# Router experts of a six-layer kernel: the gate and up bias fetched per block and added by VectorE, in place of a bias product on TensorE

## The chip, the cores and the metric

The kernel runs on 1 core of a Trainium2 chip. The metric is the device time of one execution in microseconds (us); less is better.

## What is computed

Six residual layers follow each other on a tensor x of 4 sequences x 256 tokens x 256 channels, each closed by a layer norm: an attention with a triangular solve, experts chosen by token id, experts chosen by a router, a retention, a recurrence and a mixture of experts. The change is in the third, the router experts (16 experts, 4 for each token):

```python
def _L0_ffn_ref(hidden_states, router_weight, router_bias, gate_up_proj, gate_up_proj_bias, down_proj, down_proj_bias):
    ...
    gate_up = jnp.einsum('th,ehd->etd', x, gate_up_proj) + gate_up_proj_bias[:, None, :]
    gate = gate_up[..., ::2]
    up = gate_up[..., 1::2]
    gate = jnp.minimum(gate, LIMIT)
    up = jnp.clip(up, -LIMIT, LIMIT)
    glu = gate * jax.nn.sigmoid(gate * ALPHA)
    out = jnp.einsum('etd,edh->eth', (up + 1.0) * glu, down_proj) + down_proj_bias[:, None, :]
    out = out * router_scores.T[:, :, None]
    out = out.sum(axis=0)
```

## The kernel before, in words

**The layer ahead** (layer0_experts_by_token_in) also prepares the routing. Its function prepare (lines 1045 to 1057) adds 1 to the up half of the bias, `gub` (16 experts x 512), and splits `gub` into three bf16 parts on VectorE. SyncE waits for them and sends them to three partitions of `bias3` with three transfers (lines 989 to 991). Each token's row of 273 values (its 256 channels, its number, 16 scores) is scattered by GpSimd to the DRAM tensor `rows_x`, sorted by expert. `table` holds, for each of 47 blocks of 128 sorted rows, the first row and the expert.

**The layer of the change** (layer0_experts_by_router_in, from line 1283) runs over 47 blocks j of 128 rows, unrolled. For each block:

- SyncE (lines 1319 to 1328) reads the block's first row from `table` and issues the load of `xb` (128 x 273 values, one of XS = 10 buffers). For j >= 10 it first waits until the sum of block j - 10 is written and its buffer is read. Completion counts in x_in[j % 5], 16 a transfer. Right after block 10's load it issues the ten loads for the retention layer (g["retention"][1], lines 1526 to 1535): three weights, `xpos`, `decay`, `average`, and four loads of single elements.
- TensorE: turn(j) transposes `xb` (line 1446); project(j) forms 128 x 512 gate and up values in PSUM bank j % 2: first a bf16 product of 3 rows of ones with the three parts of the expert's bias (line 1454), then two fp32 products (line 1456, two recorded products each, so four a block); turn_hidden(j) transposes the hidden values (line 1467); down(j) is the second product (line 1477, four recorded a block).
- ScalarE: copy of the turned rows (line 1341), glu(j) of the gate half out of PSUM (line 1347), weigh(j) with the row's score (line 1355).
- VectorE: clip of the up half out of PSUM into `uc` (line 1392), copy of the turned hidden values of block j - 1 (line 1380), the product `hid` (line 1397).
- GpSimd: adds the weighed rows to one of two DRAM sums by token, with an indirect transfer (line 1433); before block j it waits until that of block j - 2 has landed.

The order on TensorE is written out by hand: project(j), turn_hidden(j - 1), turn(j + 2), down(j - 2). VectorE's order in block j is clip(j), copy of turned hidden (j - 1), hid(j). ScalarE's is glu(j), copy(j + 2), weigh(j - 2). After the last block the sums are read back, added and normalized.

Of the kernel before, what the change touches and what calls it, by code (L numbers as in the profile page):

```python
# [21 lines left out]
P = 128  # L22
# [106 lines left out]
def build(nc, io, consts, out, debug=None):  # L129
    with ExitStack() as ctx:  # L130
        def sb(name, shape, dt=F32):
            return ctx.enter_context(nc.sbuf_tensor(name, shape, dt))
# [812 lines left out]
def layer0_experts_by_token_in(nc, io, bank, g, sb, sem, dram):  # L945
# [6 lines left out]
    rw, rb, gub, ranker, steps, resets, small_in = (rd[n] for n in ("rw", "rb", "gub", "ranker", "steps", "resets", "small_in"))  # L952
    bias3, cast, row, token, scattered, table = (rd[n] for n in ("bias3", "cast", "row", "token", "scattered", "table"))
    ctx_n = sb("ctx_n", [P, E, TB, C])
# [11 lines left out]
    spare = ctx_n[:].rearrange("p e t c -> p (e t c)")  # L966
    gsplit = spare[0:R, 0:3 * C].bitcast(BF16).rearrange("p (n c) -> p n c", n=3)
    grest = spare[0:R, 3 * C:5 * C]
    before, used = (spare[:, BLOCKS * R * i:BLOCKS * R * (i + 1)].rearrange("p (j e) -> p j e", e=R) for i in range(2))
# [13 lines left out]
    with nc.Block() as block:  # L983
        @block.sync
        def _(sp):
            sp.dma_start(ctx_n[:], io["ctx_2048"].rearrange("e (t p) c -> p e t c", p=P)).then_inc(ctx_in, 16)
            sp.dma_start(ids, io["itok_BxS_13_99985"].rearrange("(a b) t -> a (b t)", a=1).broadcast_to([P, NB * T])).then_inc(ctx_in, 16)
            g["routed"][1](sp)
            sp.wait_ge(split_s, 4)
            for n in range(3):  # L990
                sp.dma_start(bias3[n:n + 1, :].rearrange("a (e c) -> a e c", e=R), gsplit[:, n, :]).then_inc(small_in, 16)

# [30 lines left out]
        def _(dve):  # L1023
# [21 lines left out]
            def prepare():  # L1045
                dve.wait_ge(small_in, 16 * 7)
                route(nc.vector.tensor_scalar(gub[:, 1:2 * C:2], gub[:, 1:2 * C:2], 1.0, None, ALU.add))
                nc.vector.tensor_copy(cast[:], ranker[:]).then_inc(split_s, 1)
                nc.vector.memset(seen[:, 0], 0.0)
                nc.vector.memset(ones16[:], 1.0)  # L1050
                nc.vector.tensor_copy(row[:, :, C:C + 1].bitcast(I32), token[:].rearrange("p (n a) -> p n a", a=1))
                nc.vector.tensor_copy(gsplit[:, 0], gub[:]).then_inc(split_s, 1)
                dve.wait_ge(split_s, 2)
                route(nc.vector.tensor_tensor(grest, gub[:], gsplit[:, 0], ALU.subtract))
                nc.vector.tensor_copy(gsplit[:, 1], grest).then_inc(split_s, 1)
                dve.wait_ge(split_s, 3)
                nc.vector.tensor_tensor(gsplit[:, 2], grest, gsplit[:, 1], ALU.subtract).then_inc(split_s, 1)

# [48 lines left out]
            def tabulate():  # L1107
# [5 lines left out]
                route(nc.vector.tensor_tensor_scan(ends[:], ones16[:], blocks[:], 0.0, ALU.mult, ALU.add))  # L1113
                dve.wait_ge(small_in, 16 * 10)
                number = steps[:, 208:208 + BLOCKS * R].rearrange("p (j e) -> p j e", e=R)
# [132 lines left out]
def routed_inputs(io, consts, sb, sem, dram):  # L1248
# [5 lines left out]
        "resets": sb("resets", [P, NB * TB * E]), "ranker": sb("ranker", [P, 2 * P]), "steps": sb("steps", [P, 208 + BLOCKS * E]),  # L1254
        "token": sb("token", [P, NT], I32), "row": sb("row", [P, NT, WIDE]), "bias3": sb("bias3", [3, E * 2 * F], BF16),
        "cast": sb("cast", [P, 2 * P], BF16), "table": sb("table", [P, 2, BLOCKS], I32),
# [26 lines left out]
def layer0_experts_by_router_in(nc, io, consts, bank, g, sb, sem, dram):  # L1283
# [4 lines left out]
    NT = NB * TB  # L1288
    XS, XI, YS = 10, 5, 4
    ident, xn, xt, neg_half, passed = (g[n] for n in ("ident", "xn", "xt", "neg_half", "passed"))  # L1290
    rd = g["routed"][0]
    bd, row, bias3, cast, table, wgu, wd, w_in, small_in, scattered = (
        rd[n] for n in ("bd", "row", "bias3", "cast", "table", "wgu", "wd", "w_in", "small_in", "scattered"))
    gu_flat = wgu[:].rearrange("p e k n -> p (e k n)")
# [5 lines left out]
    y = sb("yw", [P, NT, C])  # L1300
    ones3 = cast[0:3, P:2 * P]
    score_t = sb("score_t", [E, NT * P])
# [6 lines left out]
    part_in = [sem(f"part_in_{n}") for n in range(NB)]  # L1309
    xt_psum, xt_s, gu_psum, gs_s, uc_s, hid_s, ht_psum, ht_s, d_psum, y_s = (  # L1310
        sem(n) for n in ("xt_psum", "xt_s", "gu_psum", "gs_s", "uc_s", "hid_s", "ht_psum", "ht_s", "d_psum", "y_s"))
    st_psum, st_s, base_s, link_s = (sem(n) for n in ("st_psum", "st_s", "base_s", "link_s"))
    ADDS = [(BLOCKS + 1) // 2, BLOCKS // 2]

    with nc.Block() as block:
        @block.sync
        def _(sp):
            sp.wait_ge(scattered, 16 * NT * 4)
            for j in range(BLOCKS):
                at = sp.value_load(table[0:1, 0, j:j + 1], min_val=0, max_val=ROWS - P)  # L1320
                if j >= XS:
                    sp.wait_ge(added[j % 2], 16 * ((j - XS) // 2 + 1))
                    sp.wait_ge(xt_psum, j - XS + 1)
                if j >= XI:
                    sp.wait_ge(x_in[j % XI], 16 * (j // XI))
                sp.dma_start(xb[:, j % XS, :], g["rows_x"][bass.ds(at, P), :]).then_inc(x_in[j % XI], 16)
                if j == XS:
                    g["retention"][1](sp)
            for s in range(2):
                sp.wait_ge(added[s], 16 * ADDS[s])  # L1330
            for b in range(NB):
                for s in range(2):
                    sp.dma_start(part[s][:, b], g["sums"][s][b * T:b * T + T].rearrange("(t p) c -> p t c", p=P)).then_inc(part_in[b], 16)

        @block.scalar
        def _(act):
# [6 lines left out]
            def glu(j):  # L1343
                act.wait_ge(uc_s, j + 1)
                if j >= 2:
                    act.wait_ge(hid_s, j - 1)
                nc.scalar.activation(gs[:, j % 2], bank(j % 2)[:, 0:2 * F:2], ACT.Gelu_apprx_sigmoid).then_inc(gs_s, 1)  # L1347

            def weigh(j):
                e = act.value_load(table[0:1, 1, j:j + 1], min_val=0, max_val=E - 1)  # L1350
                act.wait_ge(d_psum, j + 1)
                if j >= YS:
                    act.wait_ge(added[j % 2], 16 * ((j - YS) // 2 + 1))
                act.wait_ge(x_in[j % XI], 16 * (j // XI + 1))
                nc.scalar.activation(y[:, j % YS], bank(6 + j % 2)[:, 0:C], ACT.Copy,  # L1355
                                     scale=xb[:, j % XS, bass.ds(e + (C + 1), 1)]).then_inc(y_s, 1)
# [18 lines left out]
        def _(dve):  # L1375
# [11 lines left out]
            for j in range(BLOCKS):  # L1387
                dve.wait_ge(gu_psum, j + 1)
                if j >= 2:
                    dve.wait_ge(hid_s, j - 1)  # L1390
                    dve.wait_ge(ht_psum, j - 1)
                nc.vector.tensor_scalar(uc[:, j % 2], bank(j % 2)[:, 1:2 * F:2], 1.0 - LIMIT, 1.0 + LIMIT, ALU.max, ALU.min).then_inc(uc_s, 1)  # L1392
                if j:
# [46 lines left out]
        def _(pe):  # L1440
            def turn(j):
                pe.wait_ge(x_in[j % XI], 16 * (j // XI + 1))
                if j >= 2:
# [5 lines left out]
            def project(j, e):  # L1449
                pe.wait_ge(xt_s, j + 1)  # L1450
                if j >= 2:
                    pe.wait_ge(gs_s, j - 1)
                    pe.wait_ge(uc_s, j - 1)
                nc.tensor.matmul(bank(j % 2), ones3, bias3[:, bass.ds(e * (2 * F), 2 * F)], start=True, stop=False)
                for k in range(CC):
                    mm = nc.tensor.matmul(bank(j % 2), xbt[:, j % 2, k, :], gu_flat[:, bass.ds(e * (4 * F) + k * 2 * F, 2 * F)],  # L1456
                                          start=False, stop=(k == CC - 1))
                mm.then_inc(gu_psum, 1)
# [27 lines left out]
            for b in range(NB):  # L1486
                for t in (2 * b, 2 * b + 1):
                    mm = nc.tensor.matmul(bank(4 + b)[:, t % 2 * C:t % 2 * C + C], score_t[:, t * P:t * P + P], bd[:], start=True, stop=True)
                mm.then_inc(st_psum, 1)
            pe.wait_ge(small_in, 16 * 10)  # L1490
            for j in range(2):
                turn(j)
            es = []
            for j in range(BLOCKS):
                es.append(pe.value_load(table[0:1, 1, j:j + 1], min_val=0, max_val=E - 1))
                project(j, es[j])
                if j:
                    turn_hidden(j - 1)
                if j + 2 < BLOCKS:
                    turn(j + 2)  # L1500
                if j >= 2:
                    down(j - 2, es[j - 2])
            turn_hidden(BLOCKS - 1)
            for j in range(BLOCKS - 2, BLOCKS):
# [598 lines left out]
```

## Time and profile before

| | us |
|---|---|
| median of 3 runs | 1044.86 |
| the runs | 1041.34, 1044.86, 1052.36 |
| the profiled execution, its time | 1044.56 |
| its span, first to last instruction | 1042.8 |
| TensorE's first product of the 47 blocks to its last | 580.0 to 748.3 |

The span is what the profile's instructions cover; the time has 1.8 us more around it. All times of a row count from the span's start. A product's recorded end is modelled and lies behind the time at which its last column entered, so the spacing of starts, not the duration, tells what a product costs in a dense stream.

### The profile page before, as it was taken

The numbers are of one execution on the slowest core, as the hardware profiler recorded it, in microseconds if no ns is written. First come the engines' busy times: TensorE is split into PE (matmuls) and PEld (weight loads), VectorE is DVE, ScalarE is ACT, GpSimd is POOL, SyncE is SP. The second block draws the span as 40 slices with busy tenths as digits, with TensorE's granted clock in tenths as the row PEclk, the third lists the DMA queues.
The fourth block names the chain that finished last, engine by engine and source line by source line (L and its number), as shares of the span: only waits on it lengthen the run. The fifth ranks groups of instructions, "written<-read, shape, count | busy, mean of one in ns | idle before, by whom it ended". The sixth has DMA issues, their size and how long they took to land. (4 is left out here: it accounts for less than half of the span.)

```text
span 1042.8 us, 16347 instructions
## 1 busy us (share of the span) xinstructions
PE 736.1 (71%) x5441; PEld 541.7 (52%) x5441; DVE 613.3 (59%) x1698; ACT 304.8 (29%) x723; POOL 183.9 (18%) x156
## 2 busy tenths in 40 slices
PE   3576797769878988958972999999637672000195
PEld 1445686558657877846861555555325451000084
DVE  3689777747787775125773333333247876888413
ACT  1646531455138315012420233333222210100100
POOL 0202002100110000000265144444410001232201
PEclk9766656875678557567995799999959976555588
DMA  3034000610043007009522264444333000000001
GB/s 111 1 102 137 2 2 2 191 51 2 1 136 96 1 6 224 2 21 377 195 76 95 73 150 78 74 82 71 42 126 119 1 0 0 0 0 0 1 1 40
DMA packets 62224, 70.09 MB, mean 67 GB/s; under 512 B 5696, under 2 KB 56368, under 8 KB 62144
## 3 DMA queue, kind: packets, MB, share of 16 engines
q1 hardware_dynamic: 53840, 58.41, 17.9%
q0 software_dynamic: 8304, 10.64, 6.1%
q8 instruction: 47, 0.77, 0.3%
q14 instruction: 33, 0.27, 0.1%
HBM read 34.62 MB, written 34.17 MB: 66 GB/s over the span
## 5 line engine op out<-in xcount | busy, mean ns | idle before, releaser
L1456 PE MATMUL ps<-l0f_wgu,l0f_xbt 128*128 x188 | 95.0, 628 | 0.0
L1433 POOL DMA_INDIRECT sums<-l0f_yw,l0f_xb x47 | 72.8, 1549 | 114.4 <-ACT l0f_yw L1355 94.2
L1392 DVE TENSOR_SCALAR l0f_uc<-ps 128x256 f32<-128x256 f32 x47 | 19.9, 424 | 102.1 <-PE ps L1456 102.1
L807 PE MATMUL ps<-l0a_u,l0a_e_t 32*32 32x16 f32 (+2 forms) x768 | 69.9, 210 | 1.9 <-ACT l0a_u L458 1.9
L614 DVE TENSOR_TENSOR l0a_invt<-l0a_inv,l0a_low 128x110 f32<-128x110 f32 (+35 forms) x244 | 67.1, 316 | 2.1
L672 POOL COPY l0a_right<-l0a_left 128x512 bf16<-128x512 bf16 x24 | 24.1, 1048 | 237.1 <-DVE l0a_left L521 237.1
L803 PE MATMUL ps<-l0a_u,l0a_e_t 128*32 128x16 f32 x512 | 57.5, 217 | 6.4 <-ACT l0a_u L458 6.3
L807 PEld LDWEIGHTS ps<-l0a_u,l0a_e_t 32*32 32x32 f32 (+2 forms) x768 | 54.8, 141 | 9.3 <-issue 4.7
L544 DVE TENSOR_REDUCE l0a_rowmax<-ps 128x2 f32<-128x512 f32 x64 | 44.2, 691 | 23.9 <-PE ps L750 23.2
L450 ACT ACTIVATE l0a_e_nat<-ps,l0a_negmax 128x256 f32<-128x256 f32 (+1 forms) x128 | 51.8, 452 | 10.9 <-DVE l0a_negmax L550 10.8
L747 PE MATMUL ps<-l0a_masks,l0a_identb 128*128 128x256 bf16 x128 | 47.7, 373 | 10.1 <-ACT l0a_e_nat L450 8.9
L821 PE MATMUL ps<-l0a_rhs,l0a_inv_t 32*32 32x16 f32 x896 | 50.8, 206 | 4.3 <-DVE l0a_rhs L567 4.2
L470 ACT ACTIVATE l0a_e_t<-ps 128x768 f32<-128x768 f32 x64 | 47.2, 831 | 21.7 <-PE ps L782 21.7
L611 DVE TENSOR_TENSOR l0a_inv<-l0a_inv,l0a_invt 128x110 f32<-128x110 f32 (+35 forms) x244 | 53.3, 260 | 0.1
L821 PEld LDWEIGHTS ps<-l0a_rhs,l0a_inv_t 32*32 32x32 f32 x896 | 47.9, 146 | 9.6 <-issue 9.1
L458 ACT COPY l0a_u<-ps 32x128 f32<-32x128 f32 x64 | 15.7, 256 | 123.6 <-PE ps L821 123.4
L779 PE MATMUL ps<-l0a_masks,l0a_identb 128*128 128x256 bf16 x128 | 39.3, 307 | 16.5 <-DMA l0a_left_t<-l0a_nm_t 8.6
L1456 PEld LDWEIGHTS ps<-l0f_wgu,l0f_xbt 128*128 128x128 f32 x188 | 32.3, 192 | 33.9 <-issue 33.9
L803 PEld LDWEIGHTS ps<-l0a_u,l0a_e_t 128*32 128x32 f32 x512 | 42.8, 146 | 13.3 <-issue 8.7
L748 PE MATMUL ps<-l0a_right_t,l0a_left_t 96*128 96x256 bf16 x128 | 48.3, 377 | 0.0
L1477 PE MATMUL ps<-l0f_wd,l0f_hidt 128*128 x188 | 48.2, 380 | 0.0
L1347 ACT ACTIVATE l0f_gs<-ps 128x256 f32<-128x256 f32 x47 | 18.1, 385 | 99.1 <-DVE l0f_uc L1392 99.1
(362 smaller groups left out, 1664.1 us busy)
## 6 DMA issues: line engine op xcount, KB each, us to landing
rows_x<-blank SPq DMA_DIRECT2D x4, 4914.0 KB, 18.6
l0f_wgu<-in_L_ffn_gate_up_proj SPq DMA_DIRECT2D x8, 1024.0 KB, 10.7
l0f_xb<-rows_x SPq DMA_DIRECT2D x47, 136.5 KB, 2.1
l0f_wd<-in_L_ffn_down_proj SPq DMA_DIRECT2D x8, 512.0 KB, 11.5
sums<-blank SPq DMA_DIRECT2D x8, 288.0 KB, 13.7
l0f_wgu<-sums SPq DMA_DIRECT2D x8, 256.0 KB, 3.9
l1m_wv<-in_L_ffn_w_v SPq DMA_DIRECT2D x1, 2048.0 KB, 9.7
l1m_wo<-in_L_ffn_o_weights SPq DMA_DIRECT2D x1, 2048.0 KB, 15.0
```

The source lines that it names most:

```text
L450: ex = nc.scalar.activation(e_nat[:, h, lo:hi], sc[:, lo:hi], ACT.Exp, scale=0.25, bias=negmax[:, s, h:h + 1], accum_out=den[:, s, h:h + 1])
L470: nc.scalar.activation(e_t[:, k, 2 * p:2 * p + 2, :], src, ACT.Exp, scale=0.25).then_inc(e_t_s, 1)
L611: ins = nc.vector.tensor_tensor(part, part, tmp, ALU.add)
L614: ins = nc.vector.tensor_tensor(tmp, inv[:, 0:k, j:j + 1].broadcast_to([P, k, hi - lo]), col, ALU.mult)
L747: nc.tensor.matmul(dst[:, P:3 * P], identb[:], masks[:, k, :], start=True, stop=False, skip_group_check=True)
L748: nc.tensor.matmul(dst[:, 0:2 * P], left_t[0:96, k, h, P:T], right_t[0:96, h, :], start=False, stop=True, skip_group_check=True)
L803: mm = nc.tensor.matmul(dst, e_t[:, 0, h, P + Q * q:P + Q * q + Q], u1[:, 0, h, 0:D], start=True, stop=(q == 0), tile_position=(0, Q * q))
L807: mm = nc.tensor.matmul(dst, e_t[0:Q * q, 0, h, lo:lo + Q], u1[0:Q * q, t, h, 0:D], start=(t == 0), stop=True, tile_position=(0, Q * q))
L821: mm = nc.tensor.matmul(bank(SOLVE_BANK[gr])[rows, i * D:i * D + D], inv_t[rows, 1 - t, h, :], src, start=True, stop=True, tile_position=( ...
L1433: pool.indirect_dma_start(g["sums"][j % 2], at, y[:, j % YS, :], None, compute_op=ALU.add).then_inc(added[j % 2], 16)
L1456: mm = nc.tensor.matmul(bank(j % 2), xbt[:, j % 2, k, :], gu_flat[:, bass.ds(e * (4 * F) + k * 2 * F, 2 * F)], start=False, stop=(k == CC ...
L1477: mm = nc.tensor.matmul(bank(6 + j % 2)[:, 0:C], hidt[:, j % 2, k, :], wd_flat[:, bass.ds(e * (2 * C) + k * C, C)], start=(k == 0), stop=( ...
```

## The change

The three bf16 parts, their three transfers and the product of line 1454 go. `gub` (with 1 added to its up half) is written once to a DRAM tensor `bias_rows`. For each block SyncE then also loads the expert's 512 bias values to all 128 partitions (BS = 4 buffers; from block 4 on it waits for the sum z(j - 4)), behind the load of `xb(j)` and ahead of that of `xb(j + 1)`. Both transfers of a block count in the same x_in, so that turn(j) on TensorE waits for both. VectorE adds bank and bias into `z` in SBUF; clip and glu read `z`. The order on TensorE becomes project(j), turn(j + 2), down(j - 2), turn_hidden(j - 1).

```diff
+        g["bias"] = nc.dram_tensor("bias_rows", (16, 2 * C), F32, kind="Internal").ap()
...
-            sp.wait_ge(split_s, 4)
-            for n in range(3):
-                sp.dma_start(bias3[n:n + 1, :].rearrange("a (e c) -> a e c", e=R), gsplit[:, n, :]).then_inc(small_in, 16)
+            sp.wait_ge(split_s, 1)
+            sp.dma_start(g["bias"], gub[:]).then_inc(small_in, 16)
...
-                route(nc.vector.tensor_scalar(gub[:, 1:2 * C:2], gub[:, 1:2 * C:2], 1.0, None, ALU.add))
+                nc.vector.tensor_scalar(gub[:, 1:2 * C:2], gub[:, 1:2 * C:2], 1.0, None, ALU.add)
...
-                nc.vector.tensor_copy(gsplit[:, 0], gub[:]).then_inc(split_s, 1)
-                dve.wait_ge(split_s, 2)
-                route(nc.vector.tensor_tensor(grest, gub[:], gsplit[:, 0], ALU.subtract))
-                nc.vector.tensor_copy(gsplit[:, 1], grest).then_inc(split_s, 1)
-                dve.wait_ge(split_s, 3)
-                nc.vector.tensor_tensor(gsplit[:, 2], grest, gsplit[:, 1], ALU.subtract).then_inc(split_s, 1)
...
-    XS, XI, YS = 10, 5, 4
+    XS, XI, YS, BS = 10, 5, 4, 4
...
+            sp.wait_ge(small_in, 16 * 8)
             sp.wait_ge(scattered, 16 * NT * 4)
...
                 if j >= XI:
-                    sp.wait_ge(x_in[j % XI], 16 * (j // XI))
+                    sp.wait_ge(x_in[j % XI], 32 * (j // XI))
                 sp.dma_start(xb[:, j % XS, :], g["rows_x"][bass.ds(at, P), :]).then_inc(x_in[j % XI], 16)
+                e = sp.value_load(table[0:1, 1, j:j + 1], min_val=0, max_val=E - 1)
+                if j >= BS:
+                    sp.wait_ge(z_s, j - BS + 1)
+                sp.dma_start(bias[:, j % BS, :], g["bias"][bass.ds(e, 1), :].broadcast_to([P, 2 * F])).then_inc(x_in[j % XI], 16)
                 if j == XS:
                     g["retention"][1](sp)
...
             def glu(j):
-                act.wait_ge(uc_s, j + 1)
+                act.wait_ge(z_s, j + 1)
...
-                nc.scalar.activation(gs[:, j % 2], bank(j % 2)[:, 0:2 * F:2], ACT.Gelu_apprx_sigmoid).then_inc(gs_s, 1)
+                nc.scalar.activation(gs[:, j % 2], z[:, j % 2, 0:2 * F:2], ACT.Gelu_apprx_sigmoid).then_inc(gs_s, 1)
...
             for j in range(BLOCKS):
                 dve.wait_ge(gu_psum, j + 1)
+                dve.wait_ge(x_in[j % XI], 32 * (j // XI + 1))
+                if j >= 2:
+                    dve.wait_ge(gs_s, j - 1)
+                nc.vector.tensor_tensor(z[:, j % 2], bank(j % 2), bias[:, j % BS], ALU.add).then_inc(z_s, 1)
+                dve.wait_ge(z_s, j + 1)
...
-                nc.vector.tensor_scalar(uc[:, j % 2], bank(j % 2)[:, 1:2 * F:2], 1.0 - LIMIT, 1.0 + LIMIT, ALU.max, ALU.min).then_inc(uc_s, 1)
+                nc.vector.tensor_scalar(uc[:, j % 2], z[:, j % 2, 1:2 * F:2], 1.0 - LIMIT, 1.0 + LIMIT, ALU.max, ALU.min).then_inc(uc_s, 1)
...
                 if j >= 2:
-                    pe.wait_ge(gs_s, j - 1)
-                    pe.wait_ge(uc_s, j - 1)
-                nc.tensor.matmul(bank(j % 2), ones3, bias3[:, bass.ds(e * (2 * F), 2 * F)], start=True, stop=False)
+                    pe.wait_ge(z_s, j - 1)
...
-                                          start=False, stop=(k == CC - 1))
+                                          start=(k == 0), stop=(k == CC - 1))
...
                 project(j, es[j])
-                if j:
-                    turn_hidden(j - 1)
                 if j + 2 < BLOCKS:
                     turn(j + 2)
                 if j >= 2:
                     down(j - 2, es[j - 2])
+                if j:
+                    turn_hidden(j - 1)
```

## Rows read from the trace of the kernel before

**Rows 1.** Busy time by stretch: us, then busy us (count) per engine, granted clock, DMA share, GB/s
```profile
594.70:748.00 153.30, 152.92 (x564) 83.34 (x564) 51.20 (x130) 48.35 (x129) 67.89 (x44) 1.00 0.48 87
...
751.40:763.00 11.60, 0.00 (x0) 0.00 (x0) 4.38 (x11) 0.00 (x0) 2.43 (x2) 0.50 0.66 195
578.80:584.15 5.35, 5.22 (x10) 2.22 (x10) 0.69 (x1) 2.03 (x3) 0.00 (x0) 0.50 0.25 70
```

**Rows 2.** Timeline of one block, TensorE's products (PE) and weight loads (PEld): start, us
```profile
643.67 0.09 PEld L1454 LDWEIGHTS ps<-l0f_bias,l0f_cast 3*128 3x128 bf16 x1 [0.33 <-issue]
...
643.99 0.30 PEld L1456 LDWEIGHTS ps<-l0f_wgu,l0f_xbt 128*128 128x128 f32 x2 [0.23 <-issue]
643.99 1.98 PE L1456 MATMUL ps<-l0f_wgu,l0f_xbt 128*128 x4
...
645.38 0.14 PEld L1467 LDWEIGHTS ps<-ident,l0f_hid 128*128 128x128 f32 x1 [0.24 <-issue]
645.81 0.38 PE L1467 MATMUL ps<-ident,l0f_hid 128*128 128x128 f32 x2
...
646.14 0.73 PEld L1477 LDWEIGHTS ps<-l0f_wd,l0f_hidt 128*128 128x128 f32 x4
646.25 1.03 PE L1477 MATMUL ps<-l0f_wd,l0f_hidt 128*128 x4
...
647.20 0.09 PEld L1454 LDWEIGHTS ps<-l0f_bias,l0f_cast 3*128 3x128 bf16 x1 [0.33 <-issue]
```

**Rows 3.** The same timeline, VectorE and ScalarE behind that block's products
```profile
646.01 0.42 DVE L1392 TENSOR_SCALAR l0f_uc<-ps 128x256 f32<-128x256 f32 x1 [2.16 <-PE ps L1456]
...
646.35 0.41 DVE L1380 COPY l0f_hidt<-ps 128x256 f32<-128x256 f32 x1
646.47 0.39 ACT L1347 ACTIVATE l0f_gs<-ps 128x256 f32<-128x256 f32 x1 [2.11 <-DVE l0f_uc L1392]
...
646.95 0.42 DVE L1397 SCALAR_TENSOR_TENSOR l0f_hid<-l0f_gs,l0f_uc 128x256 f32<-128x256 f32 x1 [0.19 <-ACT l0f_gs L1347]
```

**Rows 4.** Timelines of TensorE where the rows or the type of its weights change
```profile
576.97 1.91 PE L1488 MATMUL ps<-l0f_bd,l0f_score_t 16*128 16x256 f32 x4
...
578.80 0.72 PEld L1446 LDWEIGHTS ps<-ident,l0f_xb 128*128 128x128 f32 x4 [0.65 <-issue]
...
508.37 1.03 PE L1237 MATMUL ps<-ct,l0x_hid 128*128 128x256 f32 x4
...
509.02 0.10 PEld L1214 LDWEIGHTS ps<-l0x_selb,l0f_cast 128*128 128x128 bf16 x1
```

**Rows 5.** Lines L1384 and L1047 by themselves: ns min/median/max, first and last start
```profile
L1384 DVE TENSOR_TENSOR xn<-ps,xn x4: 692/692/692, 573.8 to 578.9; 128x512 f32<-128x512 f32 x4
...
L1047 DVE TENSOR_SCALAR l0f_gub<-l0f_gub x1: 275/275/275, 489.3 to 489.3; 16x256 f32<-16x256 f32 x1
```

**Rows 6.** Timeline of SyncE's DMA issues, ahead of and behind the retention loads
```profile
574.21 5.84 SPq L1326 DMA_DIRECT2D l0f_xb<-rows_x  x6
...
596.10 0.43 SPq L1529 DMA_DIRECT2D l1r_w_nat<-in_L_attn_wqkv  x1
...
602.82 13.53 SPq L1326 DMA_DIRECT2D l0f_xb<-rows_x  x5
```

**Rows 7.** Line L1326, issue to landing: from 602 to 604 us, then from 613 to 730 us
```profile
DMA to landing us min/median/max: 7.2/7.2/7.2
...
DMA to landing us min/median/max: 1.9/2.1/2.7
```

**Rows 8.** Timeline of VectorE: the clip of block 6
```profile
603.61 0.42 DVE L1392 TENSOR_SCALAR l0f_uc<-ps 128x256 f32<-128x256 f32 x1 [2.16 <-PE ps L1456]
```

**Rows 9.** Timeline of GpSimd: the last of the 47 sums
```profile
751.20 1.55 POOL L1433 DMA_INDIRECT sums<-l0f_yw,l0f_xb  x1 [1.13 <-DMA sums<-l0f_yw,l0f_xb]
```

**Rows 10.** Timeline of VectorE: its first operation behind prepare
```profile
494.20 0.69 DVE L1155 TENSOR_TENSOR l0x_y<-ps,xn 128x512 f32<-128x512 f32 x1 [2.01 <-PE ps L1237]
```

More of the change, by code:

```diff
@@ L952, in layer0_experts_by_token_in @@
     rw, rb, gub, ranker, steps, resets, small_in = (rd[n] for n in ("rw", "rb", "gub", "ranker", "steps", "resets", "small_in"))
-    bias3, cast, row, token, scattered, table = (rd[n] for n in ("bias3", "cast", "row", "token", "scattered", "table"))
+    cast, row, token, scattered, table = (rd[n] for n in ("cast", "row", "token", "scattered", "table"))
     ctx_n = sb("ctx_n", [P, E, TB, C])
@@ L966, in layer0_experts_by_token_in @@
     spare = ctx_n[:].rearrange("p e t c -> p (e t c)")
-    gsplit = spare[0:R, 0:3 * C].bitcast(BF16).rearrange("p (n c) -> p n c", n=3)
-    grest = spare[0:R, 3 * C:5 * C]
     before, used = (spare[:, BLOCKS * R * i:BLOCKS * R * (i + 1)].rearrange("p (j e) -> p j e", e=R) for i in range(2))
@@ L1113, in tabulate @@
                 route(nc.vector.tensor_tensor_scan(ends[:], ones16[:], blocks[:], 0.0, ALU.mult, ALU.add))
-                dve.wait_ge(small_in, 16 * 10)
                 number = steps[:, 208:208 + BLOCKS * R].rearrange("p (j e) -> p j e", e=R)
@@ L1254, in routed_inputs @@
         "resets": sb("resets", [P, NB * TB * E]), "ranker": sb("ranker", [P, 2 * P]), "steps": sb("steps", [P, 208 + BLOCKS * E]),
-        "token": sb("token", [P, NT], I32), "row": sb("row", [P, NT, WIDE]), "bias3": sb("bias3", [3, E * 2 * F], BF16),
+        "token": sb("token", [P, NT], I32), "row": sb("row", [P, NT, WIDE]),
         "cast": sb("cast", [P, 2 * P], BF16), "table": sb("table", [P, 2, BLOCKS], I32),
@@ L1288, in layer0_experts_by_router_in @@
     NT = NB * TB
-    XS, XI, YS = 10, 5, 4
+    XS, XI, YS, BS = 10, 5, 4, 4
     ident, xn, xt, neg_half, passed = (g[n] for n in ("ident", "xn", "xt", "neg_half", "passed"))
     rd = g["routed"][0]
-    bd, row, bias3, cast, table, wgu, wd, w_in, small_in, scattered = (
-        rd[n] for n in ("bd", "row", "bias3", "cast", "table", "wgu", "wd", "w_in", "small_in", "scattered"))
+    bd, row, table, wgu, wd, w_in, small_in, scattered = (
+        rd[n] for n in ("bd", "row", "table", "wgu", "wd", "w_in", "small_in", "scattered"))
     gu_flat = wgu[:].rearrange("p e k n -> p (e k n)")
@@ L1300, in layer0_experts_by_router_in @@
     y = sb("yw", [P, NT, C])
-    ones3 = cast[0:3, P:2 * P]
+    bias, z = sb("bias", [P, BS, 2 * F]), sb("z", [P, 2, 2 * F])
     score_t = sb("score_t", [E, NT * P])
@@ L1309, in layer0_experts_by_router_in @@
     part_in = [sem(f"part_in_{n}") for n in range(NB)]
-    xt_psum, xt_s, gu_psum, gs_s, uc_s, hid_s, ht_psum, ht_s, d_psum, y_s = (
-        sem(n) for n in ("xt_psum", "xt_s", "gu_psum", "gs_s", "uc_s", "hid_s", "ht_psum", "ht_s", "d_psum", "y_s"))
+    xt_psum, xt_s, gu_psum, z_s, gs_s, uc_s, hid_s, ht_psum, ht_s, d_psum, y_s = (
+        sem(n) for n in ("xt_psum", "xt_s", "gu_psum", "z_s", "gs_s", "uc_s", "hid_s", "ht_psum", "ht_s", "d_psum", "y_s"))
     st_psum, st_s, base_s, link_s = (sem(n) for n in ("st_psum", "st_s", "base_s", "link_s"))
@@ L1353, in weigh @@
                     act.wait_ge(added[j % 2], 16 * ((j - YS) // 2 + 1))
-                act.wait_ge(x_in[j % XI], 16 * (j // XI + 1))
+                act.wait_ge(x_in[j % XI], 32 * (j // XI + 1))
                 nc.scalar.activation(y[:, j % YS], bank(6 + j % 2)[:, 0:C], ACT.Copy,
@@ L1441, in turn @@
             def turn(j):
-                pe.wait_ge(x_in[j % XI], 16 * (j // XI + 1))
+                pe.wait_ge(x_in[j % XI], 32 * (j // XI + 1))
                 if j >= 2:
@@ L1489, in _ @@
                 mm.then_inc(st_psum, 1)
-            pe.wait_ge(small_in, 16 * 10)
             for j in range(2):
```

## The prediction

> **What bounds the kernel now.** I read the busy time by stretch first. From 594.7 to 748 us, where 44 of the 47 blocks lie, TensorE is busy for 152.9 of 153.3 us at the full granted clock of 2.4 GHz; VectorE is busy for a third, ScalarE less, GpSimd 67.9 us, and the 16 DMA engines for 0.48 [rows 1]. So TensorE is the bound, and what counts is how its instructions stand to each other. The timeline of one block shows that. The same load of weights, of line 1454, stands at 643.67 and at 647.20: a block takes 3.53 us [rows 2]. Within it, the four recorded fp32 products of line 1456 follow each other at (645.81 - 644.10) / 4 = 0.43 us, 644.10 being the first one's columns, 0.11 behind its load at 643.99; the four of line 1477 at 0.21. The load for line 1467 stands at 645.38, while the last product of line 1456 still streams (until 645.81): loads of 128 rows are hidden beside the product ahead.
>
> The bias product is the exception. The columns of line 1477 are in at 646.25 + 4 x 0.215 = 647.11; its next load begins at 647.20; from load to load (643.67 to 643.99) go 0.11 for the load and 0.21 for 512 columns; then the first fp32 load goes by with no product beside it, 0.11 again [rows 2]. From the last column of one block to the first of the next block's fp32 products: 647.11 to 647.63, 0.52 us, of which only 0.21 is the product. Why are two loads bare here? Two other places tell. A bf16 load of 128 rows at 509.02 begins while the last of four fp32 products streams (508.37 + 4 x 0.215 = 509.23): a change of type hides. The load at 578.80, from 16 rows to 128, doesn't: the last of four products at 0.43 us from about 577.0 is in at 578.7, and the row says 0.65 of idle before it and names nothing that it waited for [rows 4]. The 3-row weights are what bares both loads.
>
> **What the change removes.** With the product gone, block heads run from turned hidden values (128 rows, fp32) to line 1456 (128 rows, fp32), as line 1456 runs into 1467 now: the whole 0.52 goes, and the period becomes 3.53 - 0.52 = 3.01 us. 47 x 0.52 = 24.4 us; the first block ends ahead of the clock's rise at 584.15, which doesn't move with it, so that about 0.3 is lost again: 24.1. Bounds for the step: 0.21 (columns alone) and 0.52.
>
> Prepare's split (2.2 us of VectorE) gives nothing: VectorE waits 2.01 us for TensorE right behind it [rows 10], and the one transfer of 32 KB that takes the place of three is issued some 70 us ahead of its first reader.
>
> **What it adds on VectorE.** An addition of 128 x 512 out of a bank: 0.69 by line 1384, the same form. The clip reads SBUF now: between 0.275 (line 1047, the same strided form on 16 partitions) and 0.42 as before [rows 3, 5]; I take 0.42. With S the first column of a block's fp32 products, the bank is ready at S + 1.9 (644.10 to 646.01, rows 3), z at 2.6, clip at 3.1, glu beside it at 3.05. The copy of turned hidden values comes next on VectorE, and its transposes now stand last on TensorE: 1.71 + 0.22 + 0.86 + 0.22 = 3.01, with the drain about 3.2. So the copy ends at 3.6 and hid at 4.1, which is 1.1 into the next block. TensorE needs hid for the transposes at 2.8 of the next block and the copied values for line 1477 at 1.9 of it, where they have been there since 0.6. That is 1.7 and 1.3 us of cover. VectorE is busy 0.69 + 0.42 + 0.41 + 0.42 = 1.9 of 3.0 us, so it costs nothing; if the cover of 1.3 us were gone, each further 0.1 us would cost 4.7 in all. GpSimd's 1.55 us fit 3.0. The tail is longer by 0.65 us on VectorE and hidden: the last sum starts at 751.20 because it waited 1.13 us for an earlier sum's landing [rows 9].
>
> **What it adds on the queues.** SyncE issued six transfers from 574.21 to 580.05, the last 0.34 long: one per 1.10 us [rows 6], so two per block take 2.2 of 3.0 us. 128 x 2 KB against 137 KB of `xb`: the DMA share was 0.48 for some 266 KB per 3.53 us [rows 1]; by bytes it becomes 0.48 x 528/266 x 3.53/3.01 = 1.1, but 2 KB packets cost less per byte than those sums of 1 KB and rows of 1092 bytes; 0.75 is my estimate. The lead shrinks: bias(j) is issued when z(j - 4) is done and is needed by turn(j), which stands in block j - 2: 2 x 3.01 - 2.6 - 0.15 + 1.65 = 4.9 us. `xb` lands in 1.9 to 2.7 [rows 7]; a bias load should take 2 to 3.5. Covered, in the steady part.
>
> **Where the cover fails once.** Right behind block 10 the ten retention loads go into the same queue. Now they begin at 596.10, the next `xb` is issued at 602.82 and lands 7.2 later, at 610.0: 13.9 us after they began [rows 6, 7]. It doesn't hurt, as the ring is ten deep. After the change block 10's bias waits for z(6). Its bank was ready at 603.61 [rows 8]; seven heads earlier less 0.3 makes 600.27, plus 0.69 is 600.96; the retention loads begin at 601.5. The pair of block 11 is behind them: `xb` at 601.5 + 13.9 = 615.4, its bias some 0.8 behind, 616.2. TensorE wants the pair in block 9: 603.61 + 3 x 3.53 = 614.2, less ten heads and the earlier place (5.1) = 609.1. A stall of 7.1 us. And the clock: where TensorE idles long it falls to 1.2 GHz (751.4 to 763), and at its start the dense work from 578.80 ran 5.35 us at half before the rise [rows 1]. The same after the stall loses half of 5.35, 2.7. Bounds: 0 and 7 us for the stall (a queue that lets the pair pass, or not), 0 and 3.5 for the clock; I take both from the nearest rows.
>
> **Sum.** -24.1 + 7.1 + 2.7 = -14.3 us. The profiled execution took 1044.56 us (span 1042.8), so 1030.3; it stands 0.3 below the median of 1044.86, so I forecast 1030.5.
>
> **A rule of the Trainium skill** speaks against 0.52. "TensorE: Matmul & The Clock Gate", section "The mechanism", says that a weight load overlaps products in flight only when the row group differs. Loads of 128 rows would then never hide, and the head would keep one bare load. The trace has it the other way round: 128 behind 128 rows hide (line 1467 at 645.38), changes of row count don't. By the rule the sum would be that of rival B.
>
> **The rivals.**
> A, no stall: the pair of block 11 isn't held up, or the clock stays. For it: nothing else than one queue's order makes the delay. Against: that very delay is in the trace. 1044.6 - 24.1 = 1020.5, and up to 1024 with a small rest. 0.13.
> B, the head keeps one bare load of 0.11 and its step of 0.10, whatever bares it: 47 x 0.32 = 15.0, less 0.3, less 9.8, so -4.9: 1040. For it: the four weights of line 1456 come behind a read of the expert's number. Against: that read is done a block ahead, as the loads' row names nothing but issue. 0.16.
> C, only the columns go: 47 x 0.21 = 9.9, against 9.8: 1044.5. 0.08.
> D, slower: a bias load that lands late in every block. With landing time L the period is (L + 1.1) / 2 as soon as L exceeds 4.9. Against the old 3.53, with the stall's 9.8 on top (0.21 a block), the whole turns slower from a period of 3.32, that is L = 5.55. At 7.2, which the trace shows under a full queue, 4.15, 0.62 more than now in 47 blocks: +29 + 9.8, 1083; at 6.0, 3.55, +1 + 9.8: 1055. For it: 0.75 of the DMA engines, three streams in each block. Against: 1.9 to 2.7 for `xb`, and the lead of 4.9. 0.13.
>
> **How the numbers follow.** The forecast holds 0.50, with its own range 1026 to 1035 (2 us in the stall, 2 in the clock). A measurement here tells about 1% (10.4 us) from no change, so faster means below 1034.4: 0.46 of the forecast, A, and 0.03 of B: 0.62. Same: 0.04 of the forecast, 0.13 of B, C and 0.02 of D: 0.27. Slower: 0.11, the rest of D. The range from 1019 to 1045 takes in A, the forecast, B and C, and leaves D out and a little at either end.
>
> **What would show it.** Right: starts of line 1456's groups 3.01 us apart; the first weight load of a block beside line 1467's last product, with no idle of 0.33 named for it; the clip of block 40 about 0.69 + 0.04 behind its bank; one gap of TensorE of some 7 us near 609, ended by turn(11), with the granted clock at half behind it; the retention loads issued at about 601.5. Wrong: idle of TensorE before line 1446 in many blocks (D); idle before line 1477 or 1467 released by VectorE (the chain through z has more in it than 1.3 us); a period of 3.2 (B) or 3.3 (C); no gap near 609 (A).

## The result, and the profile after

The changed kernel takes 1037.89 us, the median of 12 runs (1035.86 to 1043.58), against 1046.56 for the kernel before in 12 runs that take in the three shown above. The ratio is 0.9925 with a 95% interval of 0.9905 to 0.9946: faster by 0.75%. The forecast was 1030.5, 1.4% below 1044.86. The direction held, and about half of the size.

The profiled execution took 1039.13 us (span 1037.3). Its page, part 1 and three of the costliest groups (behind the bar: busy us, mean ns of one, then the idle time ahead and who ended most of it):

```profile
PE 717.8 (69%) x5394; PEld 540.5 (52%) x5394; DVE 640.4 (62%) x1741; ACT 307.0 (30%) x723; POOL 184.2 (18%) x156
...
L1455 PE MATMUL ps<-l0f_wgu,l0f_xbt 128*128 x188 | 91.9, 612 | 0.1
...
L1388 DVE TENSOR_TENSOR l0f_z<-ps,l0f_bias 128x512 f32<-128x512 f32 x47 | 32.5, 692 | 49.2 <-PE ps L1455 49.2
...
L1343 ACT ACTIVATE l0f_gs<-l0f_z 128x256 f32<-128x256 f32 x47 | 20.8, 442 | 83.9 <-DVE l0f_z L1388 83.9
```

The bias product is gone, the addition z costs the 692 ns of line 1384 of before [rows 5], and it waits for TensorE, not TensorE for it (49.2 us in 47 additions).

One block on TensorE, loads and then products, from the timeline:

```profile
651.22 0.14 PEld L1447 LDWEIGHTS ps<-ident,l0f_xb 128*128 128x128 f32 x1 [0.24 <-issue]
651.65 0.14 PEld L1447 LDWEIGHTS ps<-ident,l0f_xb 128*128 128x128 f32 x1 [0.29 <-issue]
651.76 0.73 PEld L1476 LDWEIGHTS ps<-l0f_wd,l0f_hidt 128*128 128x128 f32 x4
652.52 0.36 PEld L1466 LDWEIGHTS ps<-ident,l0f_hid 128*128 128x128 f32 x2
652.84 0.30 PEld L1455 LDWEIGHTS ps<-l0f_wgu,l0f_xbt 128*128 128x128 f32 x2
...
649.93 1.88 PE L1455 MATMUL ps<-l0f_wgu,l0f_xbt 128*128 x4
...
652.73 0.38 PE L1466 MATMUL ps<-ident,l0f_hid 128*128 128x128 f32 x2
652.95 1.88 PE L1455 MATMUL ps<-l0f_wgu,l0f_xbt 128*128 x4
```

From 649.93 to 652.95 is 3.02 us, against 3.53 [rows 2]. The first load of the block stands at 652.84, with no idle named, beside the second of the two transposes at 652.73: no load at the head of the block is bare any more.

VectorE and ScalarE in a block of the same profile:

```profile
608.55 0.69 DVE L1388 TENSOR_TENSOR l0f_z<-ps,l0f_bias 128x512 f32<-128x512 f32 x1 [0.96 <-PE ps L1455]
...
609.27 0.45 ACT L1343 ACTIVATE l0f_gs<-l0f_z 128x256 f32<-128x256 f32 x1 [1.77 <-DVE l0f_z L1388]
609.27 0.31 DVE L1393 TENSOR_SCALAR l0f_uc<-l0f_z 128x256 f32<-128x256 f32 x1
...
609.85 0.42 DVE L1376 COPY l0f_hidt<-ps 128x256 f32<-128x256 f32 x1 [0.27 <-PE ps L1466]
...
610.19 0.42 DVE L1398 SCALAR_TENSOR_TENSOR l0f_hid<-l0f_gs,l0f_uc 128x256 f32<-128x256 f32 x1
```

The chain is that of the prediction (z, clip, copy, hid), with hid ready 0.95 us into the next block, whose products begin at 609.65; 1.1 was forecast. It answers to [rows 3].

The place where the cover fails once. SyncE's queue and TensorE, from the timeline of the changed kernel:

```profile
609.41 0.33 SPq L1322 DMA_DIRECT2D l0f_bias<-bias_rows  x1
609.78 0.44 SPq L1527 DMA_DIRECT2D l1r_w_nat<-in_L_attn_wqkv  x1
...
616.07 1.31 SPq L1533 DMA_DIRECT2D l1r_gnb<-in_L_attn_gn_bias  x2
618.21 0.35 SPq L1318 DMA_DIRECT2D l0f_xb<-rows_x  x1
619.33 0.34 SPq L1322 DMA_DIRECT2D l0f_bias<-bias_rows  x1
...
616.16 1.95 PE L1455 MATMUL ps<-l0f_wgu,l0f_xbt 128*128 x4
625.09 0.69 PE L1447 MATMUL ps<-ident,l0f_xb 128*128 128x128 f32 x2 [6.98 <-DMA l0f_bias<-bias_rows]
625.57 1.91 PE L1476 MATMUL ps<-l0f_wd,l0f_hidt 128*128 x4
627.27 0.63 PE L1466 MATMUL ps<-ident,l0f_hid 128*128 128x128 f32 x2
627.70 2.96 PE L1455 MATMUL ps<-l0f_wgu,l0f_xbt 128*128 x4
630.50 0.38 PE L1447 MATMUL ps<-ident,l0f_xb 128*128 128x128 f32 x2
```

TensorE sits idle for 6.98 us until the pair of block 11 (its `xb` and its bias) has landed, 15.3 us after the first retention load (609.78 to 625.09). Two things make up the 15.3. SyncE issues the ten loads one after the other, the last one from 616.73 on, so that `xb` goes out at 618.21, 8.4 us after the first of them, and the bias at 619.33. And that bias then takes 5.7 us to land instead of 3.8. Then TensorE runs at 1.2 GHz for a while: the four recorded products of line 1476 take 1.91 us instead of 1.03. From block 9's addition to block 10's go 12.55 us. The bias of block 10, issued ahead of the loads at 609.41, is late too: it lands 5.3 us later, and the interval of TensorE's products there is 3.49 us instead of 3.02.

Transfers of the changed kernel, size and median us from issue to landing:

```profile
l0f_bias<-bias_rows SPq DMA_DIRECT2D x47, 256.0 KB, 3.8
...
l0f_xb<-rows_x SPq DMA_DIRECT2D x47, 136.5 KB, 3.4
...
sums<-l0f_yw,l0f_xb POOLq DMA_INDIRECT x47, 5.3
```

`xb` lands in 3.4 where it took 2.1 [rows 7], and a bias load in 3.8, longer than the 2 to 3.5 forecast and 1.1 short of the lead of 4.9. The DMA share (the column before the last) from 640 to 700 us is 0.84, where 0.75 was estimated:

```profile
640.00:700.00 60.00, 60.00 (x239) 36.87 (x238) 36.11 (x80) 23.55 (x60) 29.95 (x20) 1.00 0.84 177
```

Some of the expected time went elsewhere. This is the stretch with the steepest difference ahead of the blocks, in the attention, whose code is the same; first the kernel before, then the changed one (columns as in [rows 1]).

```profile
188.00:235.00 47.00, 32.74 (x366) 27.25 (x358) 28.16 (x94) 27.41 (x62) 0.70 (x1) 0.83 0.47 134
```

```profile
188.00:239.00 51.00, 36.50 (x381) 29.98 (x370) 28.52 (x95) 27.47 (x61) 0.70 (x1) 0.73 0.48 124
```

The granted clock is 0.83 in the one and 0.73 in the other. The same work takes about 3 us more (the VectorE instructions there go from 1.15 to 4.25 us behind), and by the first product of the blocks the changed kernel's profile is 7.2 us behind (580.6 to 587.8). Over the stage of the blocks it then gains 12.4.

### The profile page after: what moved, and what is told of

Same layout as the page of the kernel before. It is cut to its first block and busy times, and to the rows that moved or that the text cites. A ratio compares the mean times of both kernels' runs of the same rounds, so it can differ in the third digit from the quotient of the medians.

```text
span 1037.3 us, 16575 instructions
## 1 busy us (share of the span) xinstructions
PE 717.8 (69%) x5394; PEld 540.5 (52%) x5394; DVE 640.4 (62%) x1741; ACT 307.0 (30%) x723; POOL 184.2 (18%) x156
## 5 line engine op out<-in xcount | busy, mean ns | idle before, releaser
L1455 PE MATMUL ps<-l0f_wgu,l0f_xbt 128*128 x188 | 91.9, 612 | 0.1
L1388 DVE TENSOR_TENSOR l0f_z<-ps,l0f_bias 128x512 f32<-128x512 f32 x47 | 32.5, 692 | 49.2 <-PE ps L1455 49.2
L459 ACT COPY l0a_u<-ps 32x128 f32<-32x128 f32 x64 | 15.7, 256 | 124.5 <-PE ps L822 124.2
L1343 ACT ACTIVATE l0f_gs<-l0f_z 128x256 f32<-128x256 f32 x47 | 20.8, 442 | 83.9 <-DVE l0f_z L1388 83.9
```

## The experiments

I use one measure throughout, the **stage**: from the first product of the gate and up values to the first read-back sum (line 1413 before, 1414 after). The rest of the span is code that no version changes, except for how the bias is prepared, some 90 us ahead of the blocks. It lies ahead of the stage, or behind it. The first three columns and the period come from the one profiled execution of each kernel; the medians and ratios come from all its executions. The period is the usual spacing of two blocks. Ratios are to the kernel before, run on the same chip.

| kernel | blocks begin | stage | behind it | period | median us | ratio (95%) |
|---|---|---|---|---|---|---|
| before | 580.6 | 177.8 | 284.3 | 3.53 | 1046.56 | |
| before_again | 582.6 | 177.6 | 284.2 | 3.53 | 1046.13 | one run |
| order_only | 581.9 | 177.8 | 284.4 | 3.53 | 1045.27 | 1.0004 (0.9983 to 1.0024) |
| rows64 | 581.2 | 177.6 | 284.3 | 3.54 | 1044.95 | one run |
| wide_product | 579.0 | 163.8 | 284.2 | 3.24 | 1030.24 | 0.9856 (0.9831 to 0.9881) |
| after | 587.8 | 165.4 | 284.1 | 3.02 | 1037.89 | 0.9925 (0.9905 to 0.9946) |
| after_again | 581.3 | 165.8 | 286.6 | 3.02 | 1038.07 | 0.9917 (0.9883 to 0.9952) |
| old_order | 582.6 | 165.1 | 284.2 | 3.02 | 1034.80 | 0.9911 (0.9879 to 0.9942) |
| elements_late | 582.0 | 163.2 | 285.9 | 3.02 | 1034.75 | 0.9915 (0.9890 to 0.9940) |
| deep_bias | 582.6 | 162.4 | 283.7 | 3.02 | 1029.09 | 0.9850 (0.9824 to 0.9875) |
| late_loads | 580.9 | 159.5 | 284.2 | 3.02 | 1030.67 | 0.9860 (0.9834 to 0.9885) |
| spread_loads | 577.9 | 160.2 | 288.7 | 3.02 | 1028.45 | 0.9840 (0.9813 to 0.9866) |
| fine_loads | 582.0 | 156.6 | 285.6 | 3.02 | 1027.09 | 0.9836 (0.9809 to 0.9864) |

### Both kernels once more

> The changed kernel once more, unaltered, for a second profile. Theory 1: the 7.8 us by which the 47 blocks began later than in the profile of before come from the stages ahead, whose code is unchanged and whose length varies from execution to execution with where TensorE's granted clock rises and falls; then this profile begins its blocks somewhere between 578 and 589 us, not at 587.8 again, and the stage of the blocks alone (first to last addition z) again takes 147.6 us, within 2. Theory 2: the new program makes the stages ahead longer by a fixed amount; then the blocks begin at 587.8 again, within 1 us.

> The kernel before once more, for a second profile. Theory 1 (stages ahead vary by the clock's phase): the blocks begin somewhere between 578 and 589 us, not at 580.0 again, and the whole time moves with it. Theory 2 (fixed by the program): they begin at 580.0 within 1 us. The period of a block is 3.53 us in either.

The changed kernel's blocks begin at 581.3 this time, not at 587.8, and the stage takes 165.8 us, as in the first profile within 0.4. The kernel before begins at 582.6 instead of 580.6. Theory 2 falls: the late start belongs to that execution, not to the program. After_again shows the same give and take behind the stage. Granted clock in the 54 us behind its rise, in the retention: before_again, after_again and, for comparison, fine_loads.

```profile
780.50:834.50 54.00, 38.05 (x197) 26.64 (x195) 38.67 (x110) 13.36 (x26) 3.52 (x4) 1.00 0.25 78
```

```profile
769.50:823.50 54.00, 40.76 (x186) 28.00 (x187) 38.76 (x110) 12.17 (x25) 3.52 (x4) 0.91 0.22 72
```

```profile
760.30:814.30 54.00, 40.15 (x184) 27.15 (x184) 38.69 (x110) 12.05 (x25) 3.51 (x4) 0.94 0.22 70
```

The code is the same there, but in two of the three the clock falls in between, and the part behind the stage is longer: 286.6 and 285.6 against 284.2. It need not stay longer. In deep_bias the clock falls as well (0.94 from 768 to 822 us), VectorE's instructions come 2.3 us later than in the kernel before, counted from the stage's end, and then the clock is up more of the time than there: 0.86 from 822 to 846 us, against 0.79 in the matching 24 us of the kernel before (833 to 857). In the end the part behind the stage takes 283.7 us, 0.6 less than in the kernel before.

### The bias product on 128 rows

```diff
-        "bias3": sb("bias3", [3, E * 2 * F], BF16)
+        "bias3": sb("bias3", [P, E * 2 * F], BF16)
...
-    ones3 = cast[0:3, P:2 * P]
+    ones3 = cast[:, P:2 * P]
...
+            nc.gpsimd.memset(bias3[:].bitcast(F32), 0.0).then_inc(wiped, 1)
...
+            sp.wait_ge(wiped, 1)
```

> The kernel before with its bias product on 128 rows of weights (ones) instead of 3, the rows of the bias tensor behind the first three set to zero on GpSimd once; same columns, same result. My theory: the two bare weight loads come from the change of row count; then the period of a block falls from 3.53 to 3.23 us, the 0.21 for the columns staying, and the kernel gains 47 x 0.3 = 14 us without any of the change's transfers: 1032 against 1046. Rival: the loads are bare because of the type (bf16 between fp32) or because of the reads of the expert's number at the head of a block; then the period stays at 3.53, or falls by one load to 3.42.

The period is 3.24 and the time falls by 1.44%, to 1030.24, without one transfer more. Its loads:

```profile
651.88 0.73 PEld L1480 LDWEIGHTS ps<-l0f_wd,l0f_hidt 128*128 128x128 f32 x4
652.64 0.10 PEld L1457 LDWEIGHTS ps<-l0f_bias,l0f_cast 128*128 128x128 bf16 x1
652.85 0.41 PEld L1459 LDWEIGHTS ps<-l0f_wgu,l0f_xbt 128*128 128x128 f32 x2
```

The bf16 load at 652.64 and the fp32 load at 652.85, as its product starts, have no idle of 0.33 and 0.23 ahead of them as in [rows 2]. The type and the read of the expert's number are the same as before, so they bare nothing. The product itself costs its columns, 0.21 to 0.22 us.

### The bias product on 64 rows

```diff
-        "bias3": sb("bias3", [3, E * 2 * F], BF16)
+        "bias3": sb("bias3", [64, E * 2 * F], BF16)
...
-    ones3 = cast[0:3, P:2 * P]
+    ones3 = cast[0:64, P:2 * P]
```

The rest is as in wide_product.

> As the kernel before, with the bias product on 64 rows of weights instead of 3 (or of 128). If any difference in row count between neighbouring products bares their loads, the period is 3.53 as with 3 rows; if only a small group of rows does, it is 3.24 as with 128.

```profile
651.26 0.09 PEld L1457 LDWEIGHTS ps<-l0f_bias,l0f_cast 64*128 64x128 bf16 x1 [0.33 <-issue]
651.58 0.30 PEld L1459 LDWEIGHTS ps<-l0f_wgu,l0f_xbt 128*128 128x128 f32 x2 [0.23 <-issue]
```

The period is 3.54, and both idle times are back. A product of 64 rows between products of 128 costs as much as one of 3. Is it the small number of rows, or the difference to the neighbours? The kernel before has 16-row weights behind 16-row weights, in the products of line 1488, at 1.2 GHz:

```profile
571.68 7.19 PE L1488 MATMUL ps<-l0f_bd,l0f_score_t 16*128 16x256 f32 x16 [1.09 <-ACT l0f_score_t L1359]
```

From the second on they start every 0.43 us, which is twice the 0.215 of the 256-column products of line 1477 at 2.4 GHz, with nothing left over for a load. So few rows alone bare nothing; a load is bare where the row count changes. That rests on one place in the trace, not on an edit of its own.

### TensorE's order alone, and the change in the old order

Order_only against the kernel before (old_order is the changed kernel with the reverse of this edit):

```diff
                 project(j, es[j])
-                if j:
-                    turn_hidden(j - 1)
...
                     down(j - 2, es[j - 2])
+                if j:
+                    turn_hidden(j - 1)
```

> The kernel before with only the new order on TensorE, bias product kept. My theory: TensorE is the bound and has the same instructions, so the period stays at 3.53 and the stage at 177.7 within 1 us; the time at 1046. Rival: the order changes which loads hide beside which product, or makes hid wait for the later transposes; then the period moves by 0.1 or more either way.

> The changed kernel with TensorE's order as before: turned hidden values right behind the gate and up products. My theory: the order is worth nothing, as hid of the block ahead is there 1.7 us before its transposes in the new order and still 0.6 us before them in the old; the period stays at 3.02 and the stage at 165.6 within 1 us. Rival: the longer chain through z makes hid late in the old order; then TensorE waits for VectorE in each block and the period is 3.1 to 3.5.

Neither moves the period (3.53 and 3.02) or the stage by more than 0.7 us. Turning the hidden values last is worth nothing here. The medians of after_again and old_order, 1038.07 and 1034.80, lie apart, but their ratios to the kernel before, 0.9917 and 0.9911, agree.

### The retention loads behind the last block

```diff
-                if j == XS:
+                if j == BLOCKS - 1:
                     g["retention"][1](sp)
```

> The changed kernel with the ten retention loads issued behind block 46's loads instead of block 10's. My theory: the pair of block 11 is held up only because it stands behind them in the queue; then the gap of 12.55 us between the additions of blocks 9 and 10 becomes 3.02 and the one before it too, the clock stays at 2.4 GHz, and the time falls by 10.1 us against the changed kernel, to 1028. Rival: the steady load on the DMA engines would hold up some pair in any case, or the loads collide with the last blocks or with the retention's start; then the time falls by 0 to 5 us.

The gap is gone: from block 3 to 43 the period is 3.02, in a few blocks up to 3.13. The stage is 6.1 us shorter than after's 165.6 (mean of two), not 10.1, as 3.7 us come back in the tail and 0.6 in the last blocks, one of which takes 3.58. It is not all the edit's: 1.0 us of the 6.1 comes from the clock, which rises 2.0 us behind the first product here and 4.5 behind it in after, so that the first interval is 3.02 instead of 4.00. From the last block's products to the first read-back sum go 19.6 us instead of 15.9. TensorE's last products and GpSimd's last sums:

```profile
724.85 1.92 PE L1476 MATMUL ps<-l0f_wd,l0f_hidt 128*128 x8
...
731.32 1.55 POOL L1434 DMA_INDIRECT sums<-l0f_yw,l0f_xb  x1 [1.25 <-DMA sums<-l0f_yw,l0f_xb]
733.17 1.55 POOL L1434 DMA_INDIRECT sums<-l0f_yw,l0f_xb  x1 [0.30 <-issue]
```

TensorE's last group of products starts at 724.85 and takes 1.92, so it ends at 726.77; the last sum starts 6.4 us behind it. In the kernel before, its start at 751.20 [rows 9] is 2.9 us behind. The rival's collision with the last blocks and the tail is real.

### Six bias buffers

```diff
-    XS, XI, YS, BS = 10, 5, 4, 4
+    XS, XI, YS, BS = 10, 5, 4, 6
```

> The changed kernel with six buffers for the bias rows instead of four, the retention loads where they were. My theory: the gap comes from the short lead, because block 10's bias and with it the retention loads wait for a late sum z; with two blocks more (6.0 us) the loads begin some 6 us earlier and the gap shrinks from 9 us (with the half clock) to between 0 and 2, and the stage to 156 to 159. Rival: the queue is held up by its own load in any case; then the gap stays over 5 us.

```profile
600.46 0.44 SPq L1527 DMA_DIRECT2D l1r_w_nat<-in_L_attn_wqkv  x1
...
610.32 1.88 PE L1455 MATMUL ps<-l0f_wgu,l0f_xbt 128*128 x4
617.87 0.69 PE L1447 MATMUL ps<-ident,l0f_xb 128*128 128x128 f32 x2 [5.67 <-DMA l0f_bias<-bias_rows]
```

My expectation failed. The gap between blocks 9 and 10 is still 10.16 us. The retention loads begin 17.9 us behind the first product (600.46 - 582.6) instead of 22.0, 4.1 earlier and not 6, since block 10's `xb` also waits until the sum of block 0 is written (it is issued at 598.99, the sum starts at 593.56). And the pair of block 11 lands 17.4 us behind them, not 15.3. By the rest of the lead the stage is 3.2 us shorter. The ten loads, not only the lead, make the gap, as the rival said: `xb` of block 11 is issued 7.5 us behind the first of them, and its bias takes 8.7 us to land. The time fell by more than the stage, to 0.9850 of the kernel before; I come back to that below.

### The element loads behind the last block, the large ones where they were

```diff
-                if j == XS:
-                    g["retention"][1](sp)
+                if j in (XS, BLOCKS - 1):
+                    g["retention"][1](sp, j > XS)
```

With False the function issues the six large loads, with True the four of two elements a row.

> The changed kernel with only the four loads of single elements issued behind the last block; the six large ones stay behind block 10. It tells which part of the loads holds the pair of block 11 up. Theory 1: both do, the large ones for some 9 us from their first issue, the element loads for the last 4 to 5 us in which the DMA engines are hardly busy; then the gap between blocks 9 and 10 falls from 11.5 to 12.1 to some 5 to 7 us, the clock may stay up, and the time falls by 5 to 7. Theory 2: it is the bytes alone, the element loads have no part; then the gap falls by under 1 us (four issues of 0.65 us on SyncE ahead of the pair are gone at least).

```profile
603.78 0.43 SPq L1528 DMA_DIRECT2D l1r_w_nat<-in_L_attn_wqkv  x1
...
609.39 0.34 SPq L1318 DMA_DIRECT2D l0f_xb<-rows_x  x1
610.49 0.34 SPq L1322 DMA_DIRECT2D l0f_bias<-bias_rows  x1
...
610.42 1.95 PE L1455 MATMUL ps<-l0f_wgu,l0f_xbt 128*128 x4
617.50 0.69 PE L1447 MATMUL ps<-ident,l0f_xb 128*128 128x128 f32 x2 [5.13 <-DMA l0f_bias<-bias_rows]
```

TensorE's wait falls from 6.98 to 5.13 us, the gap to 9.69, the stage by 2.4. That lies between the two theories. The elements have a part, of about 2 us, less than half of what I gave them; the large loads hold the pair up for the rest. The pair goes out earlier, `xb` 5.6 us behind the first load and not 8.4, but it takes longer to land: its bias lands 7.0 us after its issue, not 5.7.

### The loads one by one, and in small pieces

```diff
-                if j == XS:
-                    g["retention"][1](sp)
+                if j >= XS and (j - XS) % 3 == 0 and (j - XS) // 3 < 10:
+                    g["retention"][1](sp, (j - XS) // 3)
```

In fine_loads the two constants are 2 and 15, and the weights go in pieces of 256 KB and `decay` in four of 192 KB, 15 loads in all, one behind every second pair.

> The changed kernel with the ten retention loads issued one by one, behind the pairs of blocks 10, 13, 16 and so on to 37. My theory: one load holds a following pair up by no more than its own transfer (2.3 us for the largest), which the lead of some 4.9 us covers; no gap in the blocks and no collision with their tail, which cost the late loads 3.7 us; the stage from the first product to the first read-back sum falls to 155.7 us (165.6 in the changed kernel, 159.5 with the late loads), the time to some 1027. Rival: the loads cost the steady period something each; then some periods are over 3.02 and the stage takes 158 to 162.

> The changed kernel with the retention loads in 15 pieces of at most 256 KB, one behind every second block's pair from block 10 on. My theory: what still held blocks up with ten loads spread out (3.5 us in five gaps) were the two pieces of 768 KB; pieces of 256 KB take 0.7 us of all DMA engines each and cost nothing, so that every period is 3.02 within 0.1 and the stage from first product to first read-back sum falls from 160.2 to 156 to 157 us, the time to 1024 to 1026. Rival: any extra transfer in the steady part costs its share of the DMA engines; then more, smaller gaps add up to the same 3 to 4 us.

With ten loads the stage is 160.2: periods of 3.45, 3.95, 3.31, 4.06 and 3.87 stand out, 3.5 us over 3.02 together, at the 768 KB loads behind the pairs of blocks 10 and 22 and a 256 KB load behind that of block 16. At both large ones two pairs are late, the one issued just ahead of the load and the one behind it (the biases of blocks 22 and 23 land in 5.9 and 6.8 us). My theory fails for the large ones: they take 7.2 and 7.4 us to land, and the slack beside them was about 1 us. With 15 small ones a single period of 3.31 is left, and the stage takes 156.6, within the 156 to 157 expected. The time is 1027.09, a little above the 1024 to 1026 expected. This version is faster than the kernel before by 1.64%, and its interval lies wholly below the changed kernel's.

## Why the prediction was wrong, by its own steps

**What bounds the kernel** held. TensorE's spacing set the blocks before and after, and the bare loads beside a 3-row product were the larger part of the bias's cost: wide_product and rows64 show it. Rivals B and C fall: the period is 3.02. One reading was off, and nothing hangs on it: from 594.7 to 748 us lie 43 of the 47 blocks, not 44. The Trainium skill ("TensorE: Matmul & The Clock Gate", section "The mechanism") says in one sentence that loads hide only where row groups differ. Loads of 128 rows beside products of 128 rows hide in every kernel here (in wide_product that took 0.30 us off a block), which contradicts that sentence. The same section also names a background weight buffer through which a load can be pulled ahead, and the hidden loads fit that.

**The step of 0.52 a block** was 3.533 - 3.022 = 0.511. Over 47 blocks that is 0.4 us less.

**What it adds on VectorE** held, down to 0.69 for z. The clip takes 0.295 and not 0.42, and glu 0.44 instead of 0.385. Neither is on the path. The new order of TensorE is worth nothing, as the cover had it.

**What it adds on the queues** held in sign but with far less room than said. `xb` lands in 3.4 us and a bias in 3.8. One block at the start already waits for a bias load: its interval is 3.22 in the first profile and 3.12 in the second, instead of 3.02. Rival D didn't come about; the lead of 4.9 was 1.1 us from it.

**The stall** was forecast with 7.1 for the wait and 2.7 for the clock, 9.8 together. It was 10.1: 12.55 - 3.02 for one interval and 0.54 for the one ahead. In the second profile it was 10.3. Its cause, the ten loads behind block 10, is shown by late_loads and fine_loads, where it is gone. That the pair was held up was right. How the hold-up divides between SyncE's issuing (8.4 of the 15.3 us before `xb` goes out) and the transfers ahead of it isn't settled: where the pair goes out earlier, in elements_late and deep_bias, its bias takes longer to land, 7.0 and 8.7 us.

Together the stage was to gain 14.3 us and gained 12.1 (177.7 to 165.6, two profiles each). The 2.2 us between them are the 0.4 of the step; 0.4 of the stall; 0.5 because only 46 of the 47 products lie inside the stage; some 0.5 in the first four blocks, partly at 1.2 GHz; and 0.4 in the tail, which takes 15.9 and 16.3 us from the last block's products instead of 15.7 and was put at nothing.

**The step that failed is the sum.** It set the gain in the stage equal to the gain of the whole and so put the change of the other 865 us at nothing, without a reason. The medians fell by 8.7 us and the stage by 12.1, so 3.4 us of the gain did not arrive (4.3 by the ratio of 0.9925). The forecast gave its own range as 1026 to 1035, and 1037.89 lies above it; by its measure of 1% this is the "same" to which it gave 0.27, not the "faster" to which it gave 0.62.

What the runs show of the other 865 us is that they vary. Ahead of the blocks the granted clock rises and falls several times, at other places in each execution. Five profiles without the bias transfers begin their blocks at 579.0 to 582.6 (mean 581.1), eight with them at 577.9 to 587.8 (mean 582.2). Behind the stage the first five take 284.2 to 284.4 us, the eight 283.7 to 288.7 (mean 285.4), four of them less than 284.3. The means differ by 1.1 and 1.1 us, which is not clear of chance in so few profiles. Nor does every kernel with the transfers lose some:

| kernel | the stage gained | the median fell |
|---|---|---|
| wide_product | 13.9 | 15.7 |
| after | 12.1 | 8.7 |
| old_order | 12.6 | 9.9 |
| elements_late | 14.5 | 9.1 |
| deep_bias | 15.3 | 15.6 |
| late_loads | 18.2 | 15.3 |
| spread_loads | 17.5 | 16.3 |
| fine_loads | 21.1 | 16.7 |

The fall is against the kernel before on the same chip; the stage is from one profile, for after from two. Wide_product got more than its stage gave and deep_bias, with the transfers, got all of it. Why the clock's places move relative to the code, and whether that is where the 3.4 us went which the changed kernel lost and deep_bias did not, stays open.

## What to carry to other kernels

A small product with few rows of weights between products of 128 rows costs more than its columns: pad its weights to 128 rows with zeros and look whether the loads beside it hide again. That alone gave 1.4% here, nearly twice as much as taking the product away and fetching the bias. The fetched bias reached as much (1.4 to 1.6%) only with six bias buffers or with the retention loads moved or cut. When a transfer per block joins a queue, look for the one place where something large, or a row of many loads, is issued in the same queue; cut it into pieces that fit the lead and spread them, as each issue also takes the issuing engine's time. And a stage's gain isn't the program's: where the clock rises and falls in other stages, some of it can be given back or added, so read the stage, and judge the whole over many runs.

## What the runs showed that I had not expected

- A bf16 product of 3 or 64 rows between fp32 products of 128 rows leaves 0.30 us of bare load time in each block (3.53 or 3.54 against 3.24 with 128 rows of the same type).
- 256 KB read from one DRAM row of 2 KB to all 128 partitions takes 3.5 to 3.9 us from issue to landing at the start of the stage, against 2.1 for 137 KB from 128 rows in the kernel before. That the single row is the reason isn't shown, as the size differs too: in fine_loads the pieces of 256 KB from many rows land in 4.2 to 5.3 us, no faster than the biases beside them.
- Ten loads issued in a row take SyncE 7.6 us in the changed kernel (0.44 to 1.36 us each) and 5.9 in the kernel before (0.43 to 0.74), and the next load of the loop waits for that before it waits for the queue.
- With that load in every block the sums on GpSimd land in 5.3 us instead of 3.8 (3.9 in wide_product at nearly the same period), which two blocks of 3.02 just hold.
- VectorE's clip of every second fp32 value takes 0.295 us out of SBUF and 0.424 out of a bank; ScalarE's activation of the same shape takes 0.44 out of SBUF and 0.385 out of a bank.
